# First image's x in four transfers on two queues, its tokens ahead of the distance table, the second image's steps moved back

### Which function is being tuned?

```python
B, C, H, W = x.shape                       # 8, 256, 32, 32; N = 1024
v = jnp.einsum('oc,bcn->bno', Wv, xf)
q = jnp.einsum('ic,bcn->bni', Wq, xf)      # 64 channels
k = jnp.einsum('ic,bcn->bin', Wk, xf)
relation = softmax(jnp.einsum('bni,bim->bnm', q, k) / dist, axis=-1)
y = jnp.einsum('bnm,bmo->bno', relation, v)
u = jnp.einsum('oc,bchw->bohw', Wu, y)
x = relu(batch_norm(u) + x)                # mean and variance over all 8 images
h = group_norm(x)                          # second layer
q, k, v = split(einsum('oc,bcn->bon', qkv_w, h) + qkv_b)
attn = softmax(einsum('bcn,bcm->bnm', q, k) * scale)
return x + proj(einsum('bcm,bnm->bcn', v, attn))
```

### What does the change do?

The host stores x by halves, so that the x of one image and half is one contiguous block, `[B, 2, P, KC * HALF]`, and the tile `x_raw` has the same order. The first image's x comes in four transfers of 256 KB, two on ACT's queue (k = 0) and two on SP's (k = 1); SP waits until half 0 is there before it issues the tokens 1 to 3, the distance rows of tile 0, the tokens 4 to 7 and the rest of the distance table, in this order. The warm-up has 24 matmuls where it had 12. The order of the start is: project half 0, mean of the tokens, project half 1; ACT and DVE take K and Q apart, and Q of half 1 last; the score matmuls of tile 0 go by halves of K and each waits for its own part. The second image is projected at steps 2 and 3 (1 and 2 before), its K doubled at step 4 as before, and the third image's x is loaded at steps 5 and 6 (2 and 3 before).

```diff
--- before.py
+++ after.py
@@ -39,7 +39,7 @@
 ROWS_PER_TILE = P // SIDE
 REL_ROWS = 2 * SIDE - ROWS_PER_TILE
 QUAD, QUADS = 32, P // 32
-WARM_UP = 12
+WARM_UP = 24
 Z_SLOTS = 10
 SLOTS = (3, 2)
 
@@ -54,7 +54,7 @@
 
 def qk_step(b):
 
-    return 1 if b == 1 else NT * (b - 1)
+    return 2 if b == 1 else NT * (b - 1)
 
 
 def pool_from(n):
@@ -73,16 +73,16 @@
 
 QK = {(b, h): qk_step(b) + h for b in range(1, B) for h in range(2)}
 QK_TAKEN = {key: step + 1 for key, step in QK.items()}
-QK_LO_TAKEN = {key: step + 2 for key, step in QK.items()}
-K_DOUBLED = {b: qk_step(b) + 3 for b in range(1, B)}
-
-X_LOAD = {(b, h): (2, 3)[h] if b == 2 else NT * (b - 2) + 1 + h for b in range(2, B) for h in range(2)}
-V_SHIFT = {(b, p): NT * (b - 1) + (4 if b == 1 else 3) + p
+QK_LO_TAKEN = {key: step + (1 if key == (1, 1) else 2) for key, step in QK.items()}
+K_DOUBLED = {b: qk_step(b) + (2 if b == 1 else 3) for b in range(1, B)}
+
+X_LOAD = {(b, h): (5, 6)[h] if b == 2 else NT * (b - 2) + 1 + h for b in range(2, B) for h in range(2)}
+V_SHIFT = {(b, p): NT * (b - 1) + (5 if b == 1 else 3) + p
            for b in range(1, B) for p in range(NT // 2)}
 V_SPLIT = {(0, 2): 0, (0, 3): 0}
-V_SPLIT |= {(b, p): NT * (b - 1) + 5 + p for b in range(1, B) for p in range(NT // 2)}
+V_SPLIT |= {(b, p): NT * (b - 1) + (6 if b == 1 else 5) + p for b in range(1, B) for p in range(NT // 2)}
 V_LO_TAKEN = {(b, p): step + 2 for (b, p), step in V_SPLIT.items() if b > 0}
-TOK_LOAD = {(b, h): (2, 4)[h] if b == 1 else NT * (b - 1) + 1 + 2 * h
+TOK_LOAD = {(b, h): (2, 3)[h] if b == 1 else NT * (b - 1) + 1 + 2 * h
             for b in range(1, B) for h in range(2)}
 W0_FOLD = 3
 
@@ -100,7 +100,6 @@
 
 
 def attention_blocks(nc, x, x_tok, wqk_t, wu0_t, wv0, qkv_w, wp_t_in, params, consts, out):
-    x_v = x.rearrange("b (k p) n -> b p k n", p=P)
     out_v = out.rearrange("(k p) n -> p k n", p=P)
     by_rows = lambda a: a.rearrange("(k p) c -> p k c", p=P)
 
@@ -123,7 +122,7 @@
         m_ps = psum("m_ps")
 
 
-        x_raw = sb("x_raw", [P, KC, N])
+        x_raw = sb("x_raw", [P, 2, KC, HALF])
         in_hi = sb("in_hi", [P, KC, N], F32R)
         in_lo = sb("in_lo", [P, KC, N], F32R)
 
@@ -197,10 +196,11 @@
                              "par_loaded"))
         w0_loaded = sem("w0_loaded")
         x_loaded, tok_loaded = sems("x_loaded"), sems("tok_loaded")
+        x0_loaded = [sems(f"x0_loaded{k}_") for k in range(KC)]
         tok0_loaded = sem("tok0_loaded")
-        k_hi_done, k_lo_done, k0_twice, k_twice, q_hi_done, q_lo_done = (
-            sem(s) for s in ("k_hi_done", "k_lo_done", "k0_twice", "k_twice", "q_hi_done",
-                             "q_lo_done"))
+        k_hi_done, k_lo_done, k0_hi_twice, k0_lo_twice, k_twice, q_hi_done, q_lo_done = (
+            sem(s) for s in ("k_hi_done", "k_lo_done", "k0_hi_twice", "k0_lo_twice", "k_twice",
+                             "q_hi_done", "q_lo_done"))
         mean_set, shift_ps, shift_ready, tok_shifted, v_hi_done, v_lo_done = (
             sem(s) for s in ("mean_set", "shift_ps", "shift_ready", "tok_shifted", "v_hi_done",
                              "v_lo_done"))
@@ -262,20 +262,28 @@
 
             return 16 * QUADS * (n // SLOTS[layer])
 
+        def load_x0(engine, k, h):
+
+            engine.dma_start(x_raw[:, h, k, :], x[0, h, :, half(k)]).then_inc(x0_loaded[k][h], 16)
+
         block = ctx.enter_context(nc.Block())
 
         @block.sync
         def _(sp):
             first = (SIDE - ROWS_PER_TILE) * SIDE
             sp.dma_start(wqk_raw[:, :, :], by_rows(wqk_t)).then_inc(wqk_loaded, 16)
+            load_x0(sp, 1, 0)
+            load_x0(sp, 1, 1)
             sp.dma_start(tok[:, 0, :], x_tok[0, :, 0:C]).then_inc(tok0_loaded, 16)
+            for k in range(KC):
+                sp.wait_ge(x0_loaded[k][0], 16)
+            sp.dma_start(tok[:, 1:NT // 2, :].rearrange("p t c -> p (t c)"),
+                         x_tok[0, :, C:NT // 2 * C]).then_inc(tok_loaded[0], 16)
             sp.dma_start(inv_dist[:, first:], consts[:, 2 * P + first:]).then_inc(dist_loaded, 16)
+            sp.dma_start(tok[:, NT // 2:, :].rearrange("p t c -> p (t c)"), x_tok[0, :, NT // 2 * C:])\
+                .then_inc(tok_loaded[1], 16)
             sp.dma_start(fixed[:, 0:2 * P + first], consts[:, 0:2 * P + first])\
                 .then_inc(dist_rest_loaded, 16)
-            sp.dma_start(tok[:, 1:NT // 2, :].rearrange("p t c -> p (t c)"),
-                         x_tok[0, :, C:NT // 2 * C]).then_inc(tok_loaded[0], 16)
-            sp.dma_start(tok[:, NT // 2:, :].rearrange("p t c -> p (t c)"), x_tok[0, :, NT // 2 * C:])\
-                .then_inc(tok_loaded[1], 16)
 
             def double_k(b):
 
@@ -301,7 +309,8 @@
             def load_x(b, h):
 
                 sp.wait_ge(qk_proj, 2 * (b - 1) + h + 1)
-                sp.dma_start(x_raw[:, :, half(h)], x_v[b, :, :, half(h)]).then_inc(x_loaded[h], 16)
+                sp.dma_start(x_raw[:, h, :, :].rearrange("p k n -> p (k n)"), x[b, h])\
+                    .then_inc(x_loaded[h], 16)
 
             def load_tokens(b, h):
                 chunks = slice(h * NT // 2, (h + 1) * NT // 2)
@@ -359,27 +368,29 @@
                     pe.wait_ge(gram_added, b - 2)
                 if b >= 1:
                     pe.wait_ge(q_lo_done, 2 * b + h - 1)
-                pe.wait_ge(x_loaded[h], 16 * (b + 1))
+                    pe.wait_ge(x_loaded[h], 16 * b)
                 for k in range(KC):
-                    last = mm(m_ps[:, h, :], wqk_raw[:, k, :], x_raw[:, k, half(h)],
+                    if b == 0:
+                        pe.wait_ge(x0_loaded[k][h], 16)
+                    last = mm(m_ps[:, h, :], wqk_raw[:, k, :], x_raw[:, h, k, :],
                               k == 0, k == KC - 1)
                 last.then_inc(qk_proj, 1)
 
             def scores_0(n):
                 b, t = divmod(n, NT)
-                if t == 0:
+                if b == 0 and t % (NT // 2) == 0:
+                    pe.wait_ge(q_lo_done, t // (NT // 2) + 1)
+                elif t == 0:
                     pe.wait_ge(q_lo_done, 2 * b + 2)
-
-                    if b == 0:
-                        pe.wait_ge(k0_twice, 2)
-                    else:
-                        pe.wait_ge(k_twice, 16 * b)
+                    pe.wait_ge(k_twice, 16 * b)
                 if n >= 2:
                     pe.wait_ge(scaled, n - 1)
-                for part in range(2):
-                    for h in range(2):
-                        last = mm(s_ps[n % 2][:, h, :], qs[:, b % 2, rows(t)],
-                                  kt[:, 2 * (b % 2) + part, half(h)], part == 0, part == 1)
+                for i in range(4):
+                    part, h = (i % 2, i // 2) if n == 0 else (i // 2, i % 2)
+                    if n == 0:
+                        pe.wait_ge((k0_hi_twice, k0_lo_twice)[part], h + 1)
+                    last = mm(s_ps[n % 2][:, h, :], qs[:, b % 2, rows(t)],
+                              kt[:, 2 * (b % 2) + part, half(h)], part == 0, part == 1)
                 last.then_inc(scores[0], 1)
 
             def attend(layer, n):
@@ -522,9 +533,9 @@
             for _ in range(WARM_UP):
                 mm(s_ps[0][:, 0, 0:P], token_mean[:, :], token_mean[:, :], True, True)
             pe.wait_ge(wqk_loaded, 16)
-            for h in range(2):
-                project_qk(0, h)
+            project_qk(0, 0)
             centre()
+            project_qk(0, 1)
             for g in range(TILES + A_LAG + 1):
                 if g < TILES:
                     scores_0(g)
@@ -638,15 +649,17 @@
 
         @block.scalar
         def _(act):
-            for h in range(2):
-                act.dma_start(x_raw[:, :, half(h)], x_v[0, :, :, half(h)]).then_inc(x_loaded[h], 16)
+            load_x0(act, 0, 0)
+            load_x0(act, 0, 1)
 
             def copy(o, i):
                 return nc.scalar.activation(o, i, ACT.Copy)
 
-            def take_qk(b, h):
+            def take_k(b, h):
                 act.wait_ge(qk_proj, 2 * b + h + 1)
                 copy(kt[INTER:P, 2 * (b % 2), half(h)], m_ps[INTER:P, h, :]).then_inc(k_hi_done, 1)
+
+            def take_q(b, h):
                 copy(qs[0:INTER, b % 2, half(h)], m_ps[0:INTER, h, :]).then_inc(q_hi_done, 1)
 
             def split_v(b, pair):
@@ -688,13 +701,17 @@
             def double_k0(part, h):
 
                 act.wait_ge((k_hi_done, k_lo_done)[part], h + 1)
-                return copy(kt[0:INTER, part, half(h)], kt[INTER:P, part, half(h)].bitcast(F32))
-
-            for h in range(2):
-                take_qk(0, h)
-                double_k0(0, h)
-            for h in range(2):
-                double_k0(1, h).then_inc(k0_twice, 1)
+                copy(kt[0:INTER, part, half(h)], kt[INTER:P, part, half(h)].bitcast(F32))\
+                    .then_inc((k0_hi_twice, k0_lo_twice)[part], 1)
+
+            take_k(0, 0)
+            take_q(0, 0)
+            double_k0(0, 0)
+            double_k0(1, 0)
```

(26 more changed lines are left out.)

### What does the profiler show before the change?

How to read it: one execution, slowest core, us unless ns; L and a number is a source line. 1 busy time by engine, 2 the same in 40 slices (tenths; PEclk the granted TensorE clock), 3 DMA queues, 4 the chain that set the end, 5 groups by cost and what they waited for, 6 DMA issues and landing times.

```text
span 419.9 us, 7323 instructions; the slowest of 8 cores (413.8 to 419.9 us)
## 1 busy us (share of the span) xinstructions
PE 396.5 (94%) x2638; PEld 355.6 (85%) x2638; DVE 330.7 (79%) x527; ACT 270.2 (64%) x454; POOL 248.4 (59%) x145
## 2 busy tenths in 40 slices
PE   6697799999999999999999999999999997999995
PEld 4356779988997999899889979999999986888984
DVE  1299799988979899699889969999882366577983
ACT  2375896788578868767777877697665334335641
POOL 0365899696679678776958877698555001011421
PEclk9699899999999999999999999999999996999999
DMA  7939758857864885487568545856752000034443
GB/s 180 282 83 282 193 131 259 214 116 177 222 189 102 246 218 139 121 253 192 130 194 224 147 112 146 225 117 145 213 130 68 2 0 0 2 82 99 104 106 112
DMA packets 52531, 62.55 MB, mean 149 GB/s; under 512 B 5584, under 2 KB 45648, under 8 KB 52048
## 3 DMA queue, kind: packets, MB, share of 16 engines
q1 hardware_dynamic: 51952, 61.04, 56.3%
q10 hardware_dynamic: 544, 1.05, 0.8%
HBM read 19.60 MB, written 1.05 MB: 49 GB/s over the span
## 4 chain that ended last, share of the span: by engine, by line
PE 82%; DVE 7%; DMA 5%; ACT 2%; issue 2%; SPq 2%; POOL 1%; ACTq 0%; DVEq 0%
PE a_ps L349 45%; PE s_ps L349 18%; PE m_ps L349 17%; DMA x_raw<-x_dram 2%; DMA pt<-turned 2%; DVE turned L826 2%; SPq L297 1%; DVE neg_max L1002 1%; DVE pt_lo L836 1%; PE s_ps L479 1%; ACT pexp L755 1%; DVE pexp L813 1%; POOL in_lo L1058 1%; ACT kt L645 1%; DVE kt L989 0%
## 5 line engine op out<-in xcount | busy, mean ns | idle before, releaser
L1058 POOL TENSOR_TENSOR pt_lo<-pt,pt_hi 128x1024 fp32r<-128x1024 f32 (+2 forms) x51 | 115.6, 2267 | 94.8 <-ACT pt_hi L645 94.4
L826 DVE STREAM_TRANSPOSE turned<-pexp 128x1024 f32<-128x1024 f32 x72 | 149.2, 2073 | 3.7 <-ACT pexp L755 3.7
L349 PE MATMUL a_ps<-v,pt_hi 128*128 128x256 f32 x752 | 137.5, 283 | 3.3 <-POOL pt_lo L1058 2.6
L349 PEld LDWEIGHTS a_ps<-v,pt_hi 128*128 128x128 f32 x752 | 118.2, 190 | 7.5 <-POOL pt_lo L1058 3.5
L349 PE MATMUL a_ps<-v,pt_lo 128*128 128x256 f32 x376 | 106.2, 282 | 0.0
L684 ACT ACTIVATE pexp<-pexp,neg_max 128x1024 f32<-128x1024 f32 x64 | 73.5, 1149 | 37.7 <-DVE neg_max L818 37.6
L813 DVE CUSTOM_DVE_ANT_0 pexp<-s_ps,fixed 128x1024 f32<-128x1024 f32 x64 | 78.0, 1218 | 18.1 <-PE s_ps L349 18.0
L349 PE MATMUL s_ps<-kt,qs 128*128 128x512 f32 x256 | 77.2, 425 | 2.9 <-ACT kt L645 2.5
L645 ACT ACTIVATE pt_hi<-pt 128x1024 fp32r<-128x1024 f32 (+4 forms) x59 | 54.4, 935 | 28.3 <-DMA pt<-turned 25.9
L349 PEld LDWEIGHTS a_ps<-v,pt_lo 128*128 128x128 f32 x376 | 71.7, 191 | 0.0
L349 PE MATMUL a_ps<-v,in_hi 128*128 128x256 f32 x336 | 62.7, 287 | 2.8 <-POOL in_lo L1058 2.8
(11 more groups left out here) (125 smaller groups left out, 466.7 us busy)
## 6 DMA issues: line engine op xcount, KB each, us to landing
pt<-turned SPq DMA_DIRECT2D x288, 128.0 KB, 2.7
tok<-x_tok_dram SPq DMA_DIRECT2D x15, 512.0 KB, 6.4
x_raw<-x_dram SPq DMA_DIRECT2D x14, 512.0 KB, 4.7
kt<-kt SPq DMA_DIRECT2D x7, 512.0 KB, 4.9
x_raw<-x_dram ACTq DMA_DIRECT2D x2, 512.0 KB, 7.7
tok<-qkv_w_dram SPq DMA_DIRECT2D x1, 768.0 KB, 5.0
out_dram<-u SPq DMA_DIRECT2D x3, 256.0 KB, 2.9
fixed<-consts_dram SPq DMA_DIRECT2D x1, 576.0 KB, 13.5
```

The lines of the kernel that those rows point to most:

```text
L349: return nc.tensor.matmul(o, a, b, start=start, stop=stop)
L826: nc.vector.transpose(turned_32[:, slot, :, :, :].rearrange("p q a c -> p a q c"), pexp[:, n % 2, :].rearrange("p (a r q) -> p a q r", a=N ...
L1058: nc.gpsimd.tensor_tensor(by_quadrants(pt_lo, layer, n, part), by_chunks(layer, n, part), by_quadrants(pt_hi, layer, n, part).bitcast(F32) ...
```

### How fast was the old version?

| what | value |
|---|---|
| time, median of 3 runs | 423.62 us (422.19 to 424.69) |
| the profiled execution | 421.67 us; span of its slowest core, 0: 419.9 us |
| spans of the 8 cores | 413.8 to 419.9 us |
| granted clock, mean by core | 0.980 to 0.988 |
| busy in the span | PE 94%, DVE 79%, ACT 64%, POOL 59% |
| chain that ended last | PE 82%, DVE 7%, DMA 5% |

### Faster or slower?

The kernel now needs 0.78% less time.

The kernel takes 420.7 us (median of 20 runs) where the kernel before, run beside it, took 424.32 (20 runs): a ratio of 0.9922, 95% interval 0.99 to 0.9943. In every ratio only executions count in which neither die ran slow; here the six above 435 us are left out, while the medians are of all 20. The executions that were profiled took 420.72 us after and 421.67 before, so the trace of before is one of a quick execution and shows less of the gain than the times do.

What follows compares the result with a forecast made beforehand. PE hardly stops from 55 us, so the change is worth what it moves that stretch's start: 4.5 us from the start plus about 1 us from relieved moves, 5.5 us, from 423.6 to 418.1 us, range 414.8 to 421.6.

Steps and rivals of the forecast that it cites:

- PE hardly stops after 55 us: PE from 55 us on: busy 24.81 of 25 us at full clock, so only moving that stretch's start gains.
- The start: Before tile 0: half 0 projected by 10.5 us, half 1 by 13.0 instead of 15.1, DVE taking scores at 15.3.
- 4.9 us of lead: DVE takes tile 0's scores at 15.3 us, not 20.18; of these 4.9 us, 4.5 were counted as gain.
- POOL, forecast to start on the tokens at about 12 us: POOL at the start: begins on the tokens at about 12 us instead of 17.68, so it will not become the limit.
- little is ahead of x: First loads: only weights, x and one token tile ahead, some 1.3 MB, 4.5 us after issue; half 1 there by 8.5.
- The relief of the moves: Second image's projections and loads, a step or more later, should relieve the move taking 6.81 us: about 1 us.
- the term of 4.5 us: Start of the kernel: gain counted from DVE taking tile 0's scores 4.9 us earlier.
- the term of 1 us: Second image's later projections and loads: about 1 us from relieving the 6.81 us move the chain waits for.
- The rival of the other side: Warm-up to 10.1 us leaves 1 us gain; loads hitting steps 5, 6 moves cost 2 to 3: 425 us; slower 0.04.
- its first pace: Warm-up on PE: the first 24 records take 4.53 us; 24 more were forecast to take 2.9 and end near 8.5.

### Why was the prediction right in its direction and too high in its size?

**The main cause.** The gain comes from the loads of the third image's x, put from steps 2 and 3 to steps 5 and 6, and not from the new start. With the loads alone moved the kernel took 0.9921 of the time before, against 0.9922 for the whole change; with all the moved steps and the old start 0.9909; with the new start and the old steps 0.9995. Before, the 512 KB loads of x ran beside the 128 KB quadrant moves of tile 2; on core 0 these moves took up to 6.8 us to land, and up to 4.3 with the loads moved. ACT waited 4.0 us (mean of 8 cores) for the moves of tile 2, ahead of exponentials that the next tiles needed, and 2.2 us with the loads alone moved. With the other steps moved too it waited 0.9 us, but 2.0 instead of 0.6 for the moves of tile 0, so these steps add no relief at the moves. From tile 1 to tile 8 DVE took 29.1 us with the loads alone moved, instead of 31.1. The traces, one execution of each kernel, do not show the whole of the time's gain: from tile 1 to tile 16 it was 65.2 us instead of 66.4 (67.1 with the projection alone moved), while the times say 3.3 us (1.6 to 5.1 by the interval of the ratio). Whether the x loads or the one token load that moved with them by a step carries the gain was not tried apart. The Trainium skill, in "DMA: Bandwidth & Descriptors", section "Queues, rings and completion order", says that SP owns one ring on each of the same 16 DMA engines, and that descriptors are consumed in ring order. By that rule the moves of tile 2 stood behind a load of x and one of tokens that SP issued just before them, and with the loads moved behind that of tokens alone, and the landing times agree; that the ring, and not the plain sharing of bandwidth, sets the delay was not tried.

**That PE hardly stops after 55 us, so that only the ramp counts: right.** From tile 16 to tile 63 DVE took 220.1 us before and 220.7 after.

**The start: its projections came as forecast, its worth was wrong.** Forecast were half 0 projected by 10.5 us, half 1 by 13.0 and tile 0's scores taken at 15.3; measured on the slowest core were 10.25, 12.4 and 17.9, as DVE waited 3.92 us there for the distance rows of tile 0; in the mean of the cores tile 0's scores were taken at 16.1. The step that failed is that 4.9 us of lead would be kept but for 0.4. Three things went wrong in it. First, the 20.18 us at which DVE took tile 0 before was read on core 0, the latest of the eight (16.5 to 20.2, mean 17.9), so the lead was 1.8 us in the mean, not 4.9. Second, the sum ended at tile 0. DVE transposes tile 0 only after it has taken tile 1, tile 1 needs the rest of the distance table, and that load had been put behind the tokens: tile 1 was taken at 19.3 us, against 19.4. More executions say the same: with the old start (four kernels) tile 0 was taken at 19.0 us in the mean and tile 1 at 20.5, with the new start and either set of steps (two kernels) at 16.6 and 19.9, so 2.4 us of lead at tile 0 were 0.6 at tile 1. Third, it priced nothing for the second image's x, which now lands later. With the new start alone PE waited for it 2.7 to 7.5 us ahead of tile 2's scores, and the kernel was as slow as before. POOL, forecast to start on the tokens at about 12 us, started at 13.7 in the mean (16.4 before), on four cores because the tokens had not landed.

**The wait that the change brought, which the prediction counted on and did not price.** SP holds all further loads until half 0 of the first image's x is there; the prediction took from this that little is ahead of x, and put what comes behind at nothing. On three cores the DMA then carried nothing for 1.0 to 1.2 us, on the other five for 0 to 0.6, and the tokens, the table and the second image's x all came later. With this wait alone taken out the kernel took 0.984 of the time before, which is 6.8 us of gain by the ratio, more than the 5.5 forecast. The moved steps with the old start took 0.9909 in the same runs, so by the middles the new start is worth about 2.9 us (0.0069 of 424) once it has no such wait, though the intervals (0.98 to 0.988 and 0.9877 to 0.9941, from four and five executions) still touch. The change as made loses that to its own wait: PE stood 1.1 to 3.4 us ahead of the second image's projection on every core, and on four cores the projection then ran at a granted clock of about 0.50 (3.65 to 3.75 us instead of 1.88).

**The relief of the moves: the mechanism right, its size off.** It was put at 1 us, as a by-product of moving the second image's projections and loads; it was about 2 us between tiles 1 and 8, of which 0.8 were given back by tile 16, and by the times (3.3 us for the loads alone) it is the whole gain. So it is in part luck that the time came so near the forecast of 418.1 us: the term of 4.5 us yielded nothing in this form of the change, and the term of 1 us all of it. The profiled execution of before, 2.6 us faster than the 424.32 median, hid part of this.

**The rival of the other side did not come.** It had the warm-up run on to 10.1 us and the later loads collide with the moves of steps 5 and 6. The warm-up did not run on at its first pace to 10.1 us but ended at 8.5, as forecast, and the later loads did not hold steps 5 and 6 up: from tile 1 to 8 the kernel after took 1.8 us less than before. The projection moved by a step gave nothing by itself: alone it took 0.9996 of the time before.

### What carries over to other kernels?

When a load and a small move on the critical path share the DMA, look at which steps they are issued in before making the first load faster; a load that nobody needs for six steps (the third image's x was issued at steps 2 and 3 and projected at 8 and 9) should not stand beside moves that the next step needs. Follow a gain at the start through to the stretch that sets the end, engine by engine and in each engine's order, and price every load that the new order pushes back. A wait on the issuing engine "to protect" one load can leave the DMA empty; see, on every core, whether its GB/s fall to 0 there.

### What did the runs show that was not expected?

The same start differs by 2 us from execution to execution: four kernels identical up to tile 1 took it at 19.4, 19.8, 21.2 and 21.6 us in the mean of their cores, so a lead of 2 us needs times, not one trace. Without SP's wait for the first half of x the loads of the first image's x suffered little from 2 MB queued behind them: in the mean of the cores the projection of half 0 started at the same time (8.6 us) and that of half 1 came 1.0 us later. And a wait of PE can be paid twice. With the new start alone PE of core 0 had no work for 5.33 us, the granted clock fell from 1.00 in 18 to 20 us to 0.50 in 22 to 26, its lower level of 1.2 GHz, and the next projection took 3.75 us instead of 1.88. Core 3 of the kernel after took 3.75 us too, after a wait of only 1.67 us, but there the clock had begun to fall before that wait (0.66 in 18 to 20 us, where PE was busy for 0.78 us of 2). It does not have to be, as core 5 of the kernel after waited 2.73 us, its clock stayed at 1.00 and its projection took 1.96. The Trainium skill says in "DMA: Bandwidth & Descriptors", section "Issuing engines are not separate DMA queues", that transfers issued by different engines run on the same 16 DMA engines. The traces agree: ACT's two transfers of x, 256 KB each and no longer 512, landed after 6.3 us (median, core 3) where they took 7.7 (core 0 of the kernel before), so half the bytes on ACT's queue, with SP's queue loading the other half, did not halve the time.
